# A chip-wide transformer kernel: where the first cross attention's input loads are requested

## The chip, the cores and the metric

One Trainium2 chip, all 8 NeuronCores of it; each core runs the same program on its own share of the tokens, and the cores exchange nothing. The time is that of the slowest core, in microseconds (us) of the device, and each kernel is run several times. The engines of a core are TensorE (PE, with PEld for its weight loads), VectorE (DVE), ScalarE (ACT), GpSimd (POOL) and SyncE (SP), which here only issues the DMA transfers and waits on semaphores.

## The reference, cut to what matters

Four transformer layers follow one another on x, 4 sequences of 1024 tokens with 320 features; the context has 64 tokens of 192 features per sequence. Only the first layer, a gated cross attention with 8 heads of 40 features over three groups of 16 context tokens, is touched:

```python
q = _heads(hidden_states @ w_q, n_heads)                       # 8 heads of 40
z_anat = _attend(q, _heads(anat_tok @ w_k, n_heads), _heads(anat_tok @ w_v, n_heads), scale)
z_dis = _attend(q, _heads(dis_tok @ w_k_dis, n_heads), _heads(dis_tok @ w_v_dis, n_heads), scale)
z_delta = _attend(q, _heads(delta_tok @ w_k_dis, n_heads), _heads(delta_tok @ w_v_dis, n_heads), scale)
z = ANAT_GATE * z_anat + DIS_GATE * z_dis + DELTA_SCALE * z_delta   # 0.5, 0.5, 1.0
out = z.transpose(0, 2, 1, 3).reshape(hidden_states.shape[0], -1, DM)
out = out @ w_out + b_out
return out + residual
```

The three token groups have 16 context tokens each, and `_attend` is scores, softmax and the product with the values. Then come a quantised self attention with cross attention and feed forward, a second such block and a last cross attention.

## The kernel before, in words

**The whole.** `program` runs stages one after the other. A stage is made of blocks; a block holds one program for each engine (`@block.sync` is SP's), and all the engines meet at its end before the next block's programs start. The first layer is `layer0` (line 165). Every core computes it for all 4 sequences, that is 32 tiles (NT) of 128 tokens, since its later self attention needs them. After it come `prepare_norm` and `project_qkv` of the stage s1q, which read all of `nc.X` and the weights that `following.load` requests.

**The first block of layer0, the folds** (lines 203 to 273). SP requests, with 14 DMAs, the context turned (`ctxT`), four key and value weights (`wkv`), the turned query weight `wqT` in two pieces (lines 209 and 210), the output weight `wo` (line 211) and the bias `bo` (line 212), and then waits until the last two have landed (`o_loaded`). TensorE projects keys and values (line 235), ScalarE copies them (line 261), VectorE (keys) and GpSimd (values) spread them by heads (line 199). Then TensorE makes 12 products of the query weight with the keys (line 250, they wait for `q_loaded` and `k_blocked`) and 12 of the values with the output weight (line 252), and ScalarE copies each out of a ring of four PSUM banks (line 268). What is left in SBUF is `wqk` and `vwo`: x times `wqk` gives the scores at once, and the probabilities times `vwo` the output.

**The second block of layer0, the attention** (lines 287 to 437). It goes over the 32 tiles, two by two (16 pairs, PAIRS). For a pair, SP loads the turned input: `xT[:, j]` (256 KB, line 300) and two pieces of `xT_rest` (32 KB each, line 302), j being k % 2, so there are two buffers; from pair 2 on SP first waits until the pair two before it was used (`scored` at k - 1). After the three loads of pair 1, SP issues `load_x(0)`, `load_x(1)` (1280 KB each, line 291: x for the residual sum, a sequence each, into `nc.X`) and `following.load(sp)`: 11 DMAs of the next stage's gain, shift and query, key and value weights (lines 118, 121, 126 and 698). After pair 2 come `load_x(2)` and `load_x(3)`. All of these are in one queue, in the order in which SP issues them.

TensorE's order is written out by hand: in round n it turns the weighted exponentials of tile n - 3 (`turn`, line 335), scores a pair when n is even (`scores`, lines 322 and 326: 8 whole matmuls and 4 on half the rows; they wait for `xT_loaded[j]`) and makes the output of tile n - 4 (`out`, line 344). VectorE does in round n: `weigh(n - 1)` (sum, reciprocal, gate, product: lines 401 to 407), `centre(n)` (largest and subtraction: lines 390 and 395; it waits for `scored`), `add(n - 4)` (line 416, with `x_loaded` for the first tile of a sequence) and the statistics of tile n - 5 (lines 447 and 449). ScalarE copies the turned tile n - 3 (line 367) and then takes the exponential of tile n (line 360). GpSimd adds the bias (line 436). Line 378 is a small memset with which VectorE begins the block.

In numbers of pairs: `centre(4)`, the first work of VectorE on pair 2, stands behind `weigh(3)`; `scores(2)` stands behind `turn(1)` on TensorE, which needs `weigh(1)` and ScalarE's copy of tile 0, and that copy stands behind the exponential of tile 2.

Of the kernel before, what the change touches and what calls it, by code (L numbers as in the profile page):

```python
# [23 lines left out]
P = 128  # L24
B, S, D = 4, 1024, 320
NT, TB = B * S // P, S // P
# [88 lines left out]
def load_rows(eng, tile, dram, sem, width, chunks=CHUNKS):  # L115

    whole = len(chunks) - 1
    eng.dma_start(tile[:, 0:whole, 0:width],
                  dram[0:whole * P].rearrange("(c p) n -> p c n", p=P)).then_inc(sem, 16)
    first, size = chunks[-1]  # L120
    eng.dma_start(tile[0:size, whole, 0:width], dram[first:first + size]).then_inc(sem, 16)
# [40 lines left out]
PAIRS = NT // 2  # L162

def layer0(nc, A, st, following):
# [8 lines left out]
    arena = Arena(nc.arena)  # L174
# [7 lines left out]
    c_loaded, q_loaded, o_loaded, x_loaded = st.sem("c_loaded"), st.sem("q_loaded"), st.sem("o_loaded"), [  # L182
        st.sem(f"x_loaded{q}") for q in range(B)]
# [2 lines left out]
    ring = st.ps("ring", [P, 4, 512])  # L186
    names = ["w_k", "w_k_dis", "w_v", "w_v_dis"]

    token_blocks = [slice(1, 2), slice(0, CK // KG0, CK // KG0 - 1)]
    groups = [slice(0, 1), slice(1, 3)]  # L190
    dims = slice(0, HD)

    def spread_heads(eng, blk, which):

        shape = [HD, H2 * G0 * B, 2, KG0]
        src = kvT[dims, which].rearrange("p j g n -> p (j g n)").rearrange("p (m k) -> p m k", k=KG0).unsqueeze(2).broadcast_to(shape)
        mask = nc.mask40[dims].unsqueeze(1).unsqueeze(3).broadcast_to(shape)
        dst = blk[dims].rearrange("p j g b n -> p (j g b n)").rearrange("p (m a k) -> p m a k", a=2, k=KG0)
        return eng.tensor_tensor(dst, src, mask, ALU.mult)
# [3 lines left out]
    with nc.Block() as block:  # L203
        @block.sync
        def _(sp):
            load_rows(sp, nc.ctxT, A["ctxT"], c_loaded, B * CK, CCHUNKS)
            for i in range(4):
                load_rows(sp, wkv[i], A["L0_" + names[i]], w_loaded[i], D, CCHUNKS)
            sp.dma_start(wqT[dims, :, 0:D], A["L0_w_qT"].rearrange("(j p) n -> p j n", p=HD)).then_inc(q_loaded, 16)
            sp.dma_start(wqT[dims, :, D:DP], A["L0_w_qT"][:, 2 * P:D].rearrange("(j p) n -> p j n", p=HD)).then_inc(q_loaded, 16)  # L210
            sp.dma_start(wo[dims], A["L0_w_out"].rearrange("(j p) n -> p j n", p=HD)).then_inc(o_loaded, 16)
            sp.dma_start(bo[:], A["L0_b_out"].partition_broadcast(P)).then_inc(o_loaded, 16)
            sp.wait_ge(o_loaded, 32)

        @block.gpsimd
        def _(pool):
            pool.memset(nc.ctxT[64:P, 1, :], 0.0).then_inc(padded, 1)
            for i in range(4):
                pool.memset(wkv[i][64:P, 1, :], 0.0).then_inc(padded, 1)
            pool.wait_ge(copied, 4)  # L220
            spread_heads(pool, vblk, 1).then_inc(v_blocked, 1)

        @block.tensor
        def _(pe):
            pe.wait_ge(c_loaded, 32)
            pe.wait_ge(padded, 5)

            for i in range(4):
                n = groups[i % 2].stop - groups[i % 2].start
                pe.wait_ge(w_loaded[i], 32)  # L230
                for j in range(H2):
                    out = ring[dims, i, j * P:j * P + n * B * KG0].rearrange("p (g b k) -> p g b k", g=n, b=B)
                    for c in range(2):
                        tokens = nc.ctxT[:, c, :].rearrange("p (b a k) -> p a b k", b=B, k=KG0)[:, token_blocks[i % 2]]
                        last = nc.tensor.matmul(out, wkv[i][:, c, j * HD:(j + 1) * HD], tokens, start=c == 0, stop=c == 1)
                last.then_inc(projected, 1)

            pe.wait_ge(q_loaded, 32)
            for f, (what, b, m) in enumerate(FOLDS):
                n = 4 + f  # L240
                pe.wait_ge(copied, n - 3)
                if f == 0:
                    pe.wait_ge(k_blocked, 1)
                if f == 3 * B:
                    pe.wait_ge(v_blocked, 1)
                    pe.wait_ge(o_loaded, 32)
                for j in range(H2):
                    if what == "k":
                        out = ring[:, n % 4, 0:W0].rearrange("p (g h) -> p g h", g=G0)[:, :, j * HKEYS:(j + 1) * HKEYS]
                        last = nc.tensor.matmul(out, wqT[dims, j, m * P:(m + 1) * P], kblk[dims, j, :, b, :], start=True, stop=True)  # L250
                    else:
                        last = nc.tensor.matmul(ring[j * HKEYS:(j + 1) * HKEYS, n % 4, 0:D], vblk[dims, j, m, b, :], wo[dims, j, :],
                                                start=True, stop=True)
                last.then_inc(projected, 1)

        @block.scalar
        def _(act):
            for i in range(4):
                n = groups[i % 2].stop - groups[i % 2].start
                act.wait_ge(projected, i + 1)  # L260
                act.activation(kvT[dims, i // 2, :, groups[i % 2], :],
                               ring[dims, i, :].rearrange("p (j g n) -> p j g n", j=H2, n=B * KG0)[:, :, 0:n, :],
                               ACT.Copy).then_inc(copied, 1)
            for f, (what, b, m) in enumerate(FOLDS):
                n = 4 + f
                act.wait_ge(projected, n + 1)
                dst = wqk[:, m, b, :] if what == "k" else vwo[:, b, m, :]
                act.activation(dst, ring[:, n % 4, 0:W0 if what == "k" else D], ACT.Copy).then_inc(copied, 1)

        @block.vector  # L270
        def _(dve):
            dve.wait_ge(copied, 2)
            spread_heads(dve, kblk, 0).then_inc(k_blocked, 1)

    xT, xT_rest = arena.sb([P, 2, 2, 2 * P]), arena.sb([P, 2, P])
    e = arena.sb([P, 4, W0])
    peT = arena.sb([P, 2, W0])
    top, tot, inv, gated = (st.sb(n, [P, 2, NS0]) for n in ("top", "tot", "inv", "gated"))
    gates = st.sb("gates", [P, NS0])
    summed_x = arena.sb([P, 2, D])  # L280
    ps_s, ps_t, ps_o = ring, st.ps("ps_t", [P, 512]), st.ps("ps_o", [P, 2, 512])
    xT_loaded = [st.sem(f"xT_loaded{j}") for j in range(2)]
    (scored, topped, centred, exped, totalled, inverted, gatesd, weighted, turned, turn_copied, outed,
     added, biased, stat_made, gates_set) = (st.sem(n) for n in (
         "scored", "topped", "centred", "exped", "totalled", "inverted", "gatesd", "weighted", "turned",
# [1 line left out]
    with nc.Block() as block:  # L287
        @block.sync
        def _(sp):
            def load_x(q):  # L290
                sp.dma_start(nc.X[:, q * TB:(q + 1) * TB, :], A["x"][q * S:(q + 1) * S].rearrange("(t p) d -> p t d", p=P)
                             ).then_inc(x_loaded[q], 16)

            for k in range(PAIRS):
                j = k % 2
                if k >= 2:

                    sp.wait_ge(scored, k - 1)
                cols = A["xT"][:, k * 2 * P:(k + 1) * 2 * P]
                sp.dma_start(xT[:, j], cols[0:2 * P].rearrange("(c p) n -> p c n", p=P)).then_inc(xT_loaded[j], 16)  # L300
                for i in range(2):
                    sp.dma_start(xT_rest[64 * i:64 * i + 64, j, :], cols[2 * P:D, i * P:(i + 1) * P]).then_inc(xT_loaded[j], 16)
                if k == 1:
                    load_x(0)
                    load_x(1)
                    following.load(sp)
                if k == 2:
                    load_x(2)
                    load_x(3)

        @block.tensor
        def _(pe):
# [1236 lines left out]
def self_attention_1(nc, A, scratch, cross):  # L1549

    Pd, Cd = scratch["ints"], scratch["shifts"]
    with Stage(nc, "s1") as keepst:
# [9 lines left out]
        with Stage(nc, "s1x") as xst:  # L1562
            nc.X = xst.sb("X", [P, NT, D])
            weights = QkvWeights(xst, A, "L1_ln1_g", "L1_ln1_b", "L1_Wq1", "L1_Wk1", "L1_Wv1")
            with Stage(nc, "l0") as st:
                layer0(nc, A, st, weights)
            with Stage(nc, "s1q") as st:
                prepare_norm(nc, st, NT)
                project_qkv(nc, st, weights, qk, vall, absmax, scratch["x"])
# [1251 lines left out]
```

## Time and profile before

| | |
|---|---|
| median of 3 runs | 2615.58 us (2612.58 to 2618.04) |
| the profiled execution, its own time | 2610.52 us |
| its span on the slowest core (core 5) | 2608.7 us; the other cores 2592.2 to 2608.3 us |
| the folds, on core 5 | 9 to 34.8 us |
| the attention of layer0, on core 5 | 35.1 to 178 us |
| DMA in the span | 113.96 MB, 44 GB/s in the mean |
| VectorE, TensorE, ScalarE busy | 72%, 83%, 66% of the span |

All times in a trace are counted from the start of that core's span. The times of a profiled execution stand against its own 2610.52 us and not against the median. "SPq" rows are SP issuing a DMA; how long such a row is says how long the issue took, not the transfer.
### The profile page before, as it was taken

How to read it: one execution, taken by the hardware profiler on the slowest of the kernel's cores; microseconds unless marked ns; L12 is line 12 of the kernel's file. 1: busy time of each engine (PE TensorE's matmuls, PEld its weight loads, DVE VectorE, ACT ScalarE, POOL GpSimd, SP SyncE). 2: the span in 40 equal slices, each digit the busy share in tenths (PEclk: the TensorE clock that was granted, in tenths of full speed). 3: DMA queues.
4: the chain of work that ended last, by engine and by line, in shares of the span. 5: the costliest groups of instructions: out<-in, count | busy, mean ns of one | idle time of the engine just before them, and what ended most of it. 6: DMA issues, size and time to landing. Idle time of an engine off the chain costs nothing. (4 is left out here: it accounts for less than half of the span.)

```text
span 2608.7 us, 26204 instructions; the slowest of 8 cores (2592.2 to 2608.7 us)
## 1 busy us (share of the span) xinstructions
PE 2167.0 (83%) x8414; PEld 786.8 (30%) x8414; DVE 1872.5 (72%) x2698; ACT 1729.3 (66%) x2622; POOL 403.4 (15%) x389
## 2 busy tenths in 40 slices
PE   6989939999999999959899899986438988986796
PEld 4657721111111111112234343334013352222343
DVE  1973329999999999967899899985873123773414
ACT  2224419999999999979989999990953102562202
POOL 0210032111111340010010100101960013011001
PEclk8999965555555555579999999998558998897798
DMA  5121021221211221122222222210233005203000
GB/s 154 51 79 38 1 51 31 49 41 29 49 28 29 52 41 26 23 54 39 38 34 34 50 38 54 34 26 20 81 92 95 0 1 100 50 13 99 16 0 10
DMA packets 61791, 113.96 MB, mean 44 GB/s; under 512 B 14492, under 2 KB 46300, under 8 KB 56636
## 3 DMA queue, kind: packets, MB, share of 16 engines
q1 hardware_dynamic: 61656, 112.31, 20.3%
q8 instruction: 67, 1.10, 0.2%
q14 instruction: 68, 0.56, 0.1%
HBM read 78.22 MB, written 26.12 MB: 40 GB/s over the span
## 5 line engine op out<-in xcount | busy, mean ns | idle before, releaser
L973 PE MATMUL s1m_ps_rows<-s1m_mks,s1m_mqs 48*128 48x512 bf16 x1280 | 659.0, 617 | 103.5 <-DMA s1m_mks<-ints 39.5
L984 DVE TENSOR_REDUCE s1r_ntops<-s1m_ps_rows 128x1 f32<-128x1024 f32 x640 | 724.1, 1212 | 23.2 <-PE s1m_ps_rows L973 23.2
L990 ACT ACTIVATE s1m_ps_rows<-s1m_ps_rows,s1r_ntops 128x1024 f32<-128x1024 f32 x640 | 698.3, 1091 | 28.8 <-DVE s1r_ntops L984 28.8
L1363 ACT ACTIVATE s1a_w<-s1a_ps_keys 128x1024 f32<-128x1024 f32 x640 | 594.7, 1101 | 26.6 <-PE s1a_ps_keys L1261 21.6
L1378 DVE TENSOR_SCALAR s1a_wq<-s1a_w 128x1024 bf16<-128x1024 f32 x640 | 436.1, 708 | 71.2 <-ACT s1a_w L1363 68.1
L1261 PE MATMUL s1a_ps_keys<-s_arena 128*128 128x512 bf16 x1280 | 373.9, 386 | 26.0 <-ACT s1a_w L1363 16.2
L973 PEld LDWEIGHTS s1m_ps_rows<-s1m_mks,s1m_mqs 48*128 48x128 bf16 x1280 | 83.0, 108 | 679.0 <-ACT s1m_ps_rows L990 617.2
L1275 PE MATMUL s1a_ps_z<-s1a_wq,s1a_vs 128*32 128x512 bf16 x1280 | 128.1, 391 | 34.1 <-DVE s1a_zs L1384 21.3
L1261 PEld LDWEIGHTS s1a_ps_keys<-s_arena 128*128 128x128 bf16 x1280 | 91.8, 98 | 182.2 <-ACT s1a_w L1363 99.9
L2703 DVE TENSOR_REDUCE s2a_halves<-s2a_ps_m 128x1 f32<-128x512 f32 x160 | 102.1, 686 | 47.7 <-PE s2a_ps_m L2590 46.9
L990 ACT ACTIVATION_READ_ACCUMULATOR s1m_ps_rows<-s1m_ps_rows,s1r_ntops 128x1 f32 x640 | 124.3, 194 | 0.0
L1768 DVE SCALAR_TENSOR_TENSOR f_inner<-f_ps_a,w_b,f_act_g 128x512 f32<-128x512 f32 x30 | 22.5, 751 | 130.7 <-ACT f_act_g L1741 130.7
L2670 ACT ACTIVATE s2a_w<-s2a_ps_s 128x1024 f32<-128x1024 f32 x80 | 78.7, 1025 | 42.8 <-PE s2a_ps_s L2609 42.7
L1741 ACT ACTIVATE f_act_g<-f_ps_g,w_b 128x512 f32<-128x512 f32 x30 | 20.7, 690 | 121.2 <-PE f_ps_a L1703 121.2
L805 ACT ACTIVATE s1q_xT<-s1q_ps_t,s1x_shift,s1x_gain 128x128 f32<-128x128 f32 x96 | 37.1, 458 | 88.3 <-PE s1q_ps_t L761 88.3
L2323 PE MATMUL k1s_ps_s<-s_arena,k1s_q_int 128*128 128x512 bf16 (+1 forms) x96 | 43.4, 544 | 61.8 <-ACT k1s_q_int L2335 61.8
L916 POOL TENSOR_SCALAR s_arena<-s_arena,s_inv 128x1024 f32<-128x1024 f32 x19 | 21.1, 1113 | 428.1 <-DMA ints<-s1m_stage 418.5
L360 ACT ACTIVATE s_arena<-s_arena 128x384 f32<-128x384 f32 x32 | 16.8, 525 | 105.9 <-DVE s_arena L395 105.9
L1275 PEld LDWEIGHTS s1a_ps_z<-s1a_wq,s1a_vs 128*32 128x32 bf16 x1280 | 33.2, 92 | 173.8 <-issue 79.9
L781 PE MATMUL s1q_ps<-s1q_xT,s1x_wqk 128*128 128x256 f32 x320 | 79.2, 395 | 3.1 <-ACT s1q_xT L805 1.7
L2590 PE MATMUL s2a_ps_m<-s2a_ks,s2a_qs 96*128 96x512 bf16 x160 | 62.9, 424 | 15.3 <-DVE s2a_halves L2703 11.5
L735 DVE TENSOR_SCALAR s1q_xn<-s1x_X,meanvar,rstd 128x320 f32<-128x320 f32 x64 | 21.3, 377 | 75.1 <-PE s1q_ps_t L761 74.8
(300 smaller groups left out, 2899.5 us busy)
## 6 DMA issues: line engine op xcount, KB each, us to landing
s_arena<-ints SPq DMA_DIRECT2D x120, 128.0 KB, 10.5
ints<-s1m_stage SPq DMA_DIRECT2D x12, 768.0 KB, 6.9
s1m_mqs<-ints SPq DMA_DIRECT2D x60, 128.0 KB, 3.8
s1m_mks<-ints SPq DMA_DIRECT2D x60, 128.0 KB, 5.6
s1x_X<-in_x_dram SPq DMA_DIRECT2D x4, 1280.0 KB, 12.3
x<-s1x_X SPq DMA_DIRECT2D x4, 1280.0 KB, 10.2
s_arena<-s1a_zs SPq DMA_DIRECT2D x80, 64.0 KB, 2.3
exps<-k1s_e SPq DMA_DIRECT2D x8, 640.0 KB, 3.0
```

The source lines that it names most:

```text
L781: nc.tensor.matmul(out, left(slice(0, P), c), right(slice(0, P), c), start=c == 0, stop=False)
L973: last = nc.tensor.matmul(ps[:, m % 4, c * 512:(c + 1) * 512], qs[n % 2][:, h, t * P:(t + 1) * P], ks[n % 2][:, h, c * 512:(c + 1) * 512], ...
L984: dve.tensor_reduce(ntops[:, m:m + 1], ps[:, m % 4, :], AX_X, ALU.max, negate=True).then_inc(topped, 1)
L990: act.activation(ps[:, m % 4, :], ps[:, m % 4, :], ACT.Exp, bias=ntops[:, m:m + 1], accum_out=sums[:, m:m + 1]).then_inc(exped, 1)
L1261: last = nc.tensor.matmul(ps_s[:, m % SB, a * 512:(a + 1) * 512], ks[n % 2][:, h, kt * P:(kt + 1) * P], qs[n % 2][:, h, qh * 512:(qh + 1) ...
L1275: last = nc.tensor.matmul(ps_z[32 * h:32 * h + 32, :], vs[:, n % 2, h, kt, :], wq[:, (2 * step + h // 2) % 6, (h % 2) * 512:(h % 2 + 1) * ...
L1363: act.activation(w[:, n % 4, :], ps_s[:, n % SB, :], ACT.Exp).then_inc(exped, 1)
L1378: dve.tensor_scalar(wq[:, n % 6, :], w[:, n % 4, :], MAGIC, MAGIC, ALU.add, ALU.subtract).then_inc(rounded, 1)
L2323: last = nc.tensor.matmul(ps_s[:, n % 2, c * 512:c * 512 + nh * CK], q_int[0:kc, n % 2, c, :], kblk[0:kc, c, n // TB, 0:nh, :].rearrange(" ...
L2590: nc.tensor.matmul(ps_m[:, m % 2, :], qs[g % NB][0:nr, h, t * P:(t + 1) * P], ks[g % NB][0:nr, h, half * 512:(half + 1) * 512], start=True ...
L2670: act.activation(w[:, 2 * (kt % 2) + p, :], ps_s[:, p, :], ACT.Exp, scale=float(DH) ** -0.5).then_inc(exped, 1)
L2703: dve.tensor_reduce(halves[:, g % 2].rearrange("p n a -> p (n a)")[:, m:m + 1], ps_m[:, m % 2, :], AX_X, ALU.max).then_inc(h_topped, 1)
```

## The change

The buffers `xT` and `xT_rest` and their semaphores are declared ahead of the first block, in the same order within the arena, so their places in memory stay the same. The loads of pairs 0 and 1 and of the first two sequences of x are issued by SP in the folds' block, right behind `bo` and ahead of its wait for `o_loaded`. In the second block SP starts with pair 2; `load_x(2)` and `load_x(3)` now follow pairs 3 and 5, and `following.load` follows pair 8. The other engines' programs are the same.

```diff
--- before.py
+++ after.py
@@ -186,6 +186,21 @@
     ring = st.ps("ring", [P, 4, 512])
     names = ["w_k", "w_k_dis", "w_v", "w_v_dis"]
 
+    xT, xT_rest = arena.sb([P, 2, 2, 2 * P]), arena.sb([P, 2, P])
+    xT_loaded = [st.sem(f"xT_loaded{j}") for j in range(2)]
+
+    def load_pair(sp, k):
+
+        j = k % 2
+        cols = A["xT"][:, k * 2 * P:(k + 1) * 2 * P]
+        sp.dma_start(xT[:, j], cols[0:2 * P].rearrange("(c p) n -> p c n", p=P)).then_inc(xT_loaded[j], 16)
+        for i in range(2):
+            sp.dma_start(xT_rest[64 * i:64 * i + 64, j, :], cols[2 * P:D, i * P:(i + 1) * P]).then_inc(xT_loaded[j], 16)
+
+    def load_x(sp, q):
+        sp.dma_start(nc.X[:, q * TB:(q + 1) * TB, :], A["x"][q * S:(q + 1) * S].rearrange("(t p) d -> p t d", p=P)
+                     ).then_inc(x_loaded[q], 16)
+
     token_blocks = [slice(1, 2), slice(0, CK // KG0, CK // KG0 - 1)]
     groups = [slice(0, 1), slice(1, 3)]
     dims = slice(0, HD)
@@ -210,6 +225,10 @@
             sp.dma_start(wqT[dims, :, D:DP], A["L0_w_qT"][:, 2 * P:D].rearrange("(j p) n -> p j n", p=HD)).then_inc(q_loaded, 16)
             sp.dma_start(wo[dims], A["L0_w_out"].rearrange("(j p) n -> p j n", p=HD)).then_inc(o_loaded, 16)
             sp.dma_start(bo[:], A["L0_b_out"].partition_broadcast(P)).then_inc(o_loaded, 16)
+            for k in range(2):
+                load_pair(sp, k)
+            load_x(sp, 0)
+            load_x(sp, 1)
             sp.wait_ge(o_loaded, 32)
 
         @block.gpsimd
@@ -272,14 +291,12 @@
             dve.wait_ge(copied, 2)
             spread_heads(dve, kblk, 0).then_inc(k_blocked, 1)
 
-    xT, xT_rest = arena.sb([P, 2, 2, 2 * P]), arena.sb([P, 2, P])
     e = arena.sb([P, 4, W0])
     peT = arena.sb([P, 2, W0])
     top, tot, inv, gated = (st.sb(n, [P, 2, NS0]) for n in ("top", "tot", "inv", "gated"))
     gates = st.sb("gates", [P, NS0])
     summed_x = arena.sb([P, 2, D])
     ps_s, ps_t, ps_o = ring, st.ps("ps_t", [P, 512]), st.ps("ps_o", [P, 2, 512])
-    xT_loaded = [st.sem(f"xT_loaded{j}") for j in range(2)]
     (scored, topped, centred, exped, totalled, inverted, gatesd, weighted, turned, turn_copied, outed,
      added, biased, stat_made, gates_set) = (st.sem(n) for n in (
          "scored", "topped", "centred", "exped", "totalled", "inverted", "gatesd", "weighted", "turned",
@@ -287,26 +304,14 @@
     with nc.Block() as block:
         @block.sync
         def _(sp):
-            def load_x(q):
-                sp.dma_start(nc.X[:, q * TB:(q + 1) * TB, :], A["x"][q * S:(q + 1) * S].rearrange("(t p) d -> p t d", p=P)
-                             ).then_inc(x_loaded[q], 16)
-
-            for k in range(PAIRS):
-                j = k % 2
-                if k >= 2:
-
-                    sp.wait_ge(scored, k - 1)
-                cols = A["xT"][:, k * 2 * P:(k + 1) * 2 * P]
-                sp.dma_start(xT[:, j], cols[0:2 * P].rearrange("(c p) n -> p c n", p=P)).then_inc(xT_loaded[j], 16)
-                for i in range(2):
-                    sp.dma_start(xT_rest[64 * i:64 * i + 64, j, :], cols[2 * P:D, i * P:(i + 1) * P]).then_inc(xT_loaded[j], 16)
-                if k == 1:
-                    load_x(0)
-                    load_x(1)
+            for k in range(2, PAIRS):
+
+                sp.wait_ge(scored, k - 1)
+                load_pair(sp, k)
+                if k in (3, 5):
+                    load_x(sp, k // 2 + 1)
+                if k == 8:
                     following.load(sp)
-                if k == 2:
-                    load_x(2)
-                    load_x(3)
 
         @block.tensor
         def _(pe):
```

## Rows read from the trace of the kernel before

**Rows 1.** Page part 1: busy us (share of the span) x instructions

```profile
PE 2167.0 (83%) x8414; PEld 786.8 (30%) x8414; DVE 1872.5 (72%) x2698; ACT 1729.3 (66%) x2622; POOL 403.4 (15%) x389
```

**Rows 2.** Windows: PE, PEld, DVE, ACT, POOL busy; PEclk, DMA share, GB/s

```profile
34.80:65.78 30.98, 17.08 (x43) 8.23 (x44) 10.71 (x27) 2.87 (x7) 0.00 (x0) 0.67 0.92 254
65.78:171.00 105.22, 104.24 (x420) 64.13 (x421) 97.95 (x249) 25.90 (x57) 24.16 (x28) 1.00 0.15 40
```

**Rows 3.** Waits, start of layer0: who for whom, total us, times, longest

```profile
DVE l_top L390 <- PE l_ring L326: 17.0, 2, 9.6
...
SPq L203 <- PEq L203: 16.7, 1, 16.7
```

**Rows 4.** Timeline (start us, us, engine line op), folds to attention

```profile
33.59 0.72 PE L252 MATMUL l_ring<-s_arena 80*32 80x320 f32 x8
...
35.08 0.40 SPq L300 DMA_DIRECT2D s_arena<-in_xT_dram  x1
35.15 0.13 DVE L378 MEMSET l_gates<- 128x8 f32 x3 [18.61 <-PEq L203]
```

**Rows 5.** Timeline, TensorE and VectorE on the first and third pair

```profile
38.44 5.42 PE L322 MATMUL l_ring<-s_arena 128*128 128x384 f32 x8 [4.13 <-DMA s_arena<-in_xT_dram]
...
44.83 0.56 DVE L390 TENSOR_REDUCE l_top<-l_ring 128x24 f32<-128x384 f32 x1 [9.55 <-PE l_ring L326]
...
57.77 0.56 DVE L407 TENSOR_TENSOR s_arena<-s_arena,l_gated 128x384 f32<-128x384 f32 x1
...
60.01 4.88 PE L322 MATMUL l_ring<-s_arena 128*128 128x384 f32 x8 [5.37 <-DMA s_arena<-in_xT_dram]
...
65.78 0.56 DVE L390 TENSOR_REDUCE l_top<-l_ring 128x24 f32<-128x384 f32 x1 [7.45 <-PE l_ring L326]
```

**Rows 6.** Timeline, TensorE between the second and third pair's scores

```profile
48.33 0.55 PE L335 MATMUL l_ps_t<-ident,s_arena 128*128 128x128 f32 x3
...
53.77 0.88 PE L335 MATMUL l_ps_t<-ident,s_arena 128*128 128x128 f32 x3 [4.89 <-ACT s_arena L367]
```

**Rows 7.** Timeline, the steady state, two pairs following one another

```profile
69.66 2.75 PE L322 MATMUL l_ring<-s_arena 128*128 128x384 f32 x8
...
73.30 0.56 DVE L390 TENSOR_REDUCE l_top<-l_ring 128x24 f32<-128x384 f32 x1
...
77.17 2.75 PE L322 MATMUL l_ring<-s_arena 128*128 128x384 f32 x8
```

**Rows 8.** Windows, columns as in group 2: TensorE's clock

```profile
34.40:38.40 4.00, 0.00 (x0) 0.00 (x0) 0.13 (x3) 0.41 (x1) 0.00 (x0) 0.80 0.33 90
...
36.80:43.70 6.90, 5.26 (x8) 2.52 (x8) 0.00 (x0) 0.00 (x0) 0.00 (x0) 0.51 0.79 192
...
50.48:64.10 13.62, 4.96 (x10) 2.77 (x11) 6.29 (x15) 1.81 (x4) 0.00 (x0) 0.50 1.05 299
```

**Rows 9.** Folds: second piece of the query weight, and what needs it

```profile
9.82 0.46 SPq L210 DMA_DIRECT2D s_arena<-in_L_w_qT_dram  x1
...
s_arena<-in_L_w_qT_dram SPq DMA_DIRECT2D x1, 80.0 KB, 6.4
...
16.75 8.34 PEld L250 LDWEIGHTS l_ring<-s_arena 80*128 80x128 f32 x74
```

**Rows 10.** DMA issues at 35, 36.7 and 38.4 us, us to landing; third pair's issue

```profile
s_arena<-in_xT_dram SPq DMA_DIRECT2D x1, 256.0 KB, 2.6
...
s_arena<-in_xT_dram SPq DMA_DIRECT2D x1, 256.0 KB, 3.1
...
s1x_X<-in_x_dram SPq DMA_DIRECT2D x1, 1280.0 KB, 10.2
...
51.17 0.57 SPq L300 DMA_DIRECT2D s_arena<-in_xT_dram  x1
```

**Rows 11.** Windows, columns as in group 2: bytes moved in the folds

```profile
11.30:18.20 6.90, 6.90 (x64) 6.90 (x64) 1.75 (x1) 2.23 (x5) 0.47 (x1) 1.00 0.73 161
18.20:34.40 16.20, 16.11 (x182) 12.36 (x180) 0.00 (x0) 10.47 (x24) 2.27 (x1) 1.00 0.00 1
```

## The prediction, on record before the changed kernel ran

> **What bounds the kernel now.** The page's first part shows no engine full over the whole span: TensorE 83%, VectorE 72%, ScalarE 66% [rows 1]. So the question is not which engine is busiest but what ends the waits in the stretch that the diff touches, the start of layer0. I took the stretch in windows: from 34.80 to 65.78 us VectorE works 10.71 us of 30.98, while the 16 DMA engines are 92% busy; from 65.78 to 171 us it works 97.95 of 105.22, with DMA at 15% [rows 2]. So the attention of layer0 is VectorE's own pace, except at its start. The waits tell who holds it there: VectorE's line 390 waits 17.0 us for the scores in two waits [rows 3], and in the timeline both stand behind an input load: 9.55 us ahead of 44.83 (TensorE started on pair 0 at 38.44, released by the DMA) and 7.45 us ahead of 65.78 (TensorE started on pair 2 at 60.01, again released by the DMA) [rows 5]. Meanwhile SP, which requests these loads, stood in the folds' block for 16.7 us with nothing to do but meet the other engines at its end [rows 3], and the DMA engines moved nothing from 18.20 to 34.40 us [rows 11].
>
> **The first stall.** The change asks for pairs 0 and 1 behind `bo`, at about 11.3 us, since the issue at 9.82 took 0.46 [rows 9] and two more like it follow. Now TensorE has its input when the second block begins. When is that? The first instructions of the block on SP and VectorE are at 35.08 and 35.15 [rows 4]; TensorE's is hidden by its wait, and I take 35.15. From there to VectorE's start is a pair's scores. At full clock that takes 73.30 - 69.66 = 3.64 us [rows 7]; in the cold start before it took 44.83 - 38.44 = 6.39 [rows 5]. Which one? TensorE's last fold product ends at 34.31 [rows 4], and the mean clock of 34.40 to 38.40 was 0.80, that is full for the first 2.4 us, to 36.8, though TensorE did nothing [rows 8]. The new gap is 0.84 us, so I take full clock: VectorE starts at 35.15 + 3.64 = 38.79, **6.04 us earlier**. With 6.39 it would be 41.54 and 3.29. No end of the range is above 6.04, as the block doesn't begin earlier.
>
> **The second stall.** Before, pair 2 was issued at 51.17 [rows 10], though its buffer was free when VectorE began on pair 0's scores at 44.83 [rows 5]: SP was still pushing two x loads and the 11 of `following.load` into a full queue. Now SP has nothing ahead of pair 2 and issues it at about 38.8; its three issues take some 1.7 us and a landing 2.6 [rows 10], so it is there at 43.1 if the queue is empty. Is it? Pairs 0 and 1 and two x loads are 3.28 MB. If they moved at the folds' 161 GB/s [rows 11] from 18.2 us on, they are done at 38.6, and at the 254 GB/s of [rows 2] at 31.1.
> What is late next is TensorE's order: `scores(2)` stands behind `turn(1)`, which ended at 53.77 + 0.88 = 54.65 [rows 6], 9.82 us after VectorE's start, a chain of VectorE and ScalarE work that the change leaves alone. So `scores(2)` starts at 38.79 + 9.82 = 48.61. TensorE idles there from about 42.9 to 47.7, as it did from 48.88 to 53.77 [rows 6], and as then (clock 0.50 from 50.48 [rows 8]) its clock will fall. In the row of before, scores that began cold took 65.78 - 60.01 = 5.77 us to VectorE [rows 5], and the clock rose 4.1 us after they began (64.10 [rows 8]). Now `turn(1)` wakes TensorE 0.88 us ahead of them, so the rise comes 0.88 us earlier in them, which at double speed saves half, 0.44: 5.33 us. VectorE gets pair 2 at 53.94. Its own work is done at 57.77 + 0.56 = 58.33 before [rows 5], 13.50 us after its start, so at 52.29. Of the 7.45 us of stall some 1.65 stay, by TensorE's clock: **5.80 us** come back here. Bounds: fully warm scores leave no stall (7.45); fully cold ones 5.77, that is 5.36.
>
> **The rest of the diff.** DMA beside VectorE costs nothing that shows: its line 390 took 0.56 us at 44.83, with the queue full, and 0.56 at 73.30 [rows 5, 7]. `load_x(2)`, behind pair 3, is issued at some 44 us and at 254 GB/s gone in 5.2 us, ahead of pair 4 at 54. A pair is asked for 11.4 us ahead of its use (two periods of 77.17 - 69.66 = 7.51 less the scores' 3.6 [rows 7]) and needs 1.7 + 2.6. `following.load` behind pair 8 adds 11 issues of 0.46 to 0.57 [rows 9, 10], 6 us; with pair 8's own 1.7 that is within 0.2 us of a period, so pair 9 is asked for hardly late, with 7 us to spare. Its weights are used at 171 us or later and asked for by 92. These edits: 0. What is queued behind the new loads in the first block is only SP's wait for `o_loaded`, whose cover is the 16.7 us above.
> The cost is at the folds. The second piece of the query weight lands at 9.82 + 6.4 = 16.22 and the products that need it start at 16.75 [rows 9]. Does a filled queue behind it slow it? Pair 1's big load took 3.1 us with 2.6 MB issued right behind, where pair 0's took 2.6 [rows 10]. By this nearest row 0.5 us, just inside the 0.53 of slack: 0. The far end is the slower case below.
> The Trainium skill, page "DMA: Bandwidth & Descriptors", section "Latency and other measured facts", puts an access to HBM at 0.2 us in the mean and 2 us at high load; an estimate by that page lets the piece land 1.8 us later and the folds start 1.3 us later, which would make the whole 10.5 us and the time 2605.1.
>
> **Sum.** 6.04 + 5.80 = 11.84 us. The profiled execution took 2610.52 us, so one like it should take 2598.7; the median shown, 2615.58, is 5.06 above it for reasons that no edit here touches, so the median goes to **2603.7**. Bounds of the sum: 6.04 + 7.45 = 13.5 and 3.29 + 5.36 = 8.65.
>
> **Rivals.**
> - *TensorE cold at the block's start* (the gap, or a late first instruction, counts after all): 8.65 to 9.2 us, 2606.7. Against it the 2.4 us of full clock in idleness. 0.08.
> - *Pair 2 still late:* the 3.28 MB are still in the queue when TensorE wants pair 2. Then the second stall stays and only 6.04 come, 2609.5. It begins when 3.6 MB need longer than 18.2 to 48.6 us, below 118 GB/s; the least that a busy stretch shows is 161 [rows 11], but there the other cores were less greedy. 0.05.
> - *The gain is given back:* layer0 ends earlier, and a later stage starts into something slower, or the block's end waits for the loads: 2615.6. Nothing in the rows shows such a wait. 0.04.
> - *Slower:* the new loads share the queue with the query weight in place of standing behind it. At 11.3 us 1.11 MB of weights are still to come (161 GB/s for 6.9 us [rows 11]); with 3.28 MB more all land together at 28.6 us (at 254 GB/s) to 38.6 (at 161). The folds would start 11.85 to 21.8 us late against 11.84 won: 2615.6 to 2625.6, middle 2620.6. It decides from a landing after 28.6. Against it: pair 1's 3.1 us with 2.6 MB behind, which under sharing would have been near the 10.2 of the x load [rows 10]. 0.03.
> That page's section "Queues, rings and completion order" says that each engine takes a ring's descriptors in order, though writes may finish out of order; by that rule the weight keeps its place, and pair 1's landing agrees.
>
> **How the numbers follow.** The forecast, 0.80, has 10.5 to 13.5 us. The shown runs spread over 5.5 us, so I add some 2 to each side: 2602.1 - 2 = 2600 below; above, the cold case is taken in, 2606.9 + 2.5 = 2609.5. A measurement here tells a change of 0.2%, 5.2 us, from none. Faster: 0.80 + 0.08 + half of pair 2's case = 0.90; same: the rest of it and the gain given back, 0.07; slower 0.03.
>
> **What would show it.** In the changed profile: TensorE's line 322 first at about 35.2, at full clock; VectorE's line 390 first at 38.8; the wait of pair 2 released by TensorE and not by DMA, and under 2.5 us; the line 250 still at 16.75; DMA busy from 18 to some 31 us; each later mark of layer0 about 12 us earlier, and the later stages as long as before. The forecast is wrong if line 250 starts later than 18, if line 322 waits for DMA on any pair, or if layer0 ends less than 8 us earlier.

## The result, and the profile after

The changed kernel takes 0.9952 of the time before, with a 95% interval of 0.9935 to 0.997: 2615.66 us become about 2603.1. The profiled execution took 2602.2 us, its slowest core 2600.4 us; that is 8.3 us below the profiled one of before and not 12.6, mainly because that one lay 5 us under its own median. Runs in which the cores of one die (0 to 3 or 4 to 7) show a lower clock are left out of every ratio and average, and where a profiled execution had that on cores 4 to 7, its numbers below are those of cores 0 to 3 unless all eight are named.

The page's first part hardly differs [rows 1], so the change is not in the work:

```profile
PE 2165.4 (83%) x8414; PEld 786.4 (30%) x8414; DVE 1871.6 (72%) x2698; ACT 1728.2 (66%) x2622; POOL 402.5 (15%) x389
```

The waits of the start of layer0 (who for whom, total us, times, longest), on core 7, where all rows of after come from; line 395 is what was line 390, 327 was 322, and SP's line 218 was 203:

```profile
PE l_ps_t L340 <- ACT s_arena L372: 4.9, 1, 4.9
DVE l_top L395 <- PE l_ring L331: 4.8, 2, 3.6
...
PE l_ring L327 <- PEq L218: 0.8, 1, 0.8
...
SPq L218 <- PEq L218: 17.6, 1, 17.6
```

In place of the DMA there is now TensorE ahead of VectorE, with 4.8 us in two waits in place of 17.0 [rows 3], and SP still has 17.6 us to spare in the folds' block. The timeline (start us, us, engine line op) shows both stalls:

```profile
36.47 2.82 PE L327 MATMUL l_ring<-s_arena 128*128 128x384 f32 x8 [0.81 <-PEq L218]
36.50 0.13 DVE L383 MEMSET l_gates<- 128x8 f32 x3 [18.61 <-PEq L218]
...
40.17 0.37 SPq L196 DMA_DIRECT2D s_arena<-in_xT_dram  x1
40.25 0.56 DVE L395 TENSOR_REDUCE l_top<-l_ring 128x24 f32<-128x384 f32 x1 [3.63 <-PE l_ring L331]
...
49.18 0.87 PE L340 MATMUL l_ps_t<-ident,s_arena 128*128 128x128 f32 x3 [4.89 <-ACT s_arena L372]
...
49.84 4.18 PE L327 MATMUL l_ring<-s_arena 128*128 128x384 f32 x8
...
53.18 0.56 DVE L412 TENSOR_TENSOR s_arena<-s_arena,l_gated 128x384 f32<-128x384 f32 x1
...
54.91 0.56 DVE L395 TENSOR_REDUCE l_top<-l_ring 128x24 f32<-128x384 f32 x1 [1.18 <-PE l_ring L331]
```

TensorE scores pair 0 from 36.47, right at the block's start, and VectorE follows at 40.25, 3.75 us after its own first instruction; before it was 9.68 [rows 4, 5]. Pair 2 is asked for at 40.17. Its scores wait for no load: they follow the turning that began at 49.18, and VectorE, done with its own work at 53.18 + 0.56 = 53.74, gets them 1.18 us later. Windows, with the columns of [rows 2]:

```profile
36.40:38.80 2.40, 2.33 (x7) 1.44 (x8) 0.13 (x3) 0.00 (x0) 0.00 (x0) 1.00 0.00 0
...
44.30:49.10 4.80, 0.00 (x0) 0.00 (x0) 3.48 (x8) 1.42 (x3) 0.00 (x0) 0.67 0.53 102
49.20:53.90 4.70, 4.70 (x11) 2.71 (x11) 3.71 (x10) 0.90 (x2) 0.00 (x0) 0.62 0.77 242
...
36.40:54.91 18.51, 13.56 (x43) 6.96 (x44) 10.70 (x27) 2.85 (x6) 0.00 (x0) 0.82 0.45 106
54.91:160.00 105.09, 104.11 (x419) 64.09 (x420) 97.78 (x249) 25.72 (x57) 24.12 (x28) 1.00 0.24 65
```

The clock is full in the first scores. In the gap of 4.8 us TensorE does nothing and its clock falls (0.67 in the mean), so pair 2's scores begin at the lower level (0.62 in the mean). The start of the attention now takes 18.5 us with 10.70 us of VectorE's work, in place of 31 with 10.71, and the steady part, the same 249 instructions of VectorE, takes 105.1, as before [rows 2].

The folds:

```profile
9.81 0.47 SPq L225 DMA_DIRECT2D s_arena<-in_L_w_qT_dram  x1
...
18.10 10.80 PEld L269 LDWEIGHTS l_ring<-s_arena 80*128 80x128 f32 x96
...
s_arena<-in_L_w_qT_dram SPq DMA_DIRECT2D x1, 80.0 KB, 6.2
...
18.00:30.00 12.00, 12.00 (x116) 11.44 (x118) 0.00 (x0) 6.68 (x14) 2.74 (x1) 1.00 0.90 261
30.00:34.40 4.40, 4.40 (x70) 2.08 (x65) 0.00 (x0) 3.59 (x9) 0.00 (x0) 1.00 0.05 16
```

The second piece of the query weight lands 6.2 us after its issue on this core (6.4 before [rows 9]). The means over the eight cores are 6.59 us in this execution and 6.36 before, and 6.30 in experiment 8, the changed kernel again. 3 MB move from 18 to 30 us, where nothing moved [rows 11].

One core's times hide the scatter between cores, so this table gives means over all eight (us from each core's start). "Folds" is TensorE's first fold product, "block 2" VectorE's first instruction of the second block, "VectorE pair 0" and "pair 2" its first work on those scores, and "end" the start of the reciprocal that follows layer0 (line 463 before):

```
kernel                     folds  block 2  VectorE pair 0  wait for pair 2  VectorE pair 2   end
before                     17.14   35.44       45.50            6.82            65.82      182.66
changed                    17.50   35.81       39.56            1.46            54.51      171.23
changed, again             17.40   35.70       39.45            1.31            54.26      170.98
only pairs 0 and 1 early   17.47   35.77       39.52            9.16            62.18      179.04
only later loads spread    17.47   35.77       46.25            1.38            61.12      177.85
changed, extra matmuls     16.99   35.29       39.04            0               52.45      168.69
all loads in the folds     17.43   41.23       47.20            1.21            61.90      178.62
```

### The profile page after: what moved, and what is told of

Same layout as the page of the kernel before. It is cut to its first block and busy times, and to the rows that moved or that the text cites. A ratio compares the mean times of both kernels' runs of the same rounds, so it can differ in the third digit from the quotient of the medians.

```text
span 2600.4 us, 26204 instructions; the slowest of 8 cores (2591.3 to 2600.4 us)
## 1 busy us (share of the span) xinstructions
PE 2165.4 (83%) x8414; PEld 786.4 (30%) x8414; DVE 1871.6 (72%) x2698; ACT 1728.2 (66%) x2622; POOL 402.5 (15%) x389
```

## The experiments

**1. Half of the change: pairs 0 and 1 early, the rest as before.** The edits here and below are made in the changed kernel unless said otherwise. In experiments 1 to 3 the first lines are in the folds' block, those behind the dots in the second.

```diff
             for k in range(2):
                 load_pair(sp, k)
-            load_x(sp, 0)
-            load_x(sp, 1)
...
+            load_x(sp, 0)
+            load_x(sp, 1)
+            following.load(sp)
             for k in range(2, PAIRS):
...
+                if k == 2:
+                    load_x(sp, 2)
+                    load_x(sp, 3)
```

> Only the first half of the move: pairs 0 and 1 are asked for in the folds' block, while x 0 and 1 and the next stage's weights are issued at the start of the second block and x 2 and 3 behind pair 2, as before. Two stalls, one cause each (mine): the first stall is gone, VectorE's first work on scores comes 3.7 us after the block's start and not 9.7. But SP now pushes its 13 big loads from 35.1 us on, they took 12.75 us before, so pair 2 is issued at about 47.8 and there at 55 to 57, and VectorE's wait for it grows from 7.1 us to 8.5 to 10. Layer0 ends 3 to 5 us earlier than in the kernel before, about 2611.5 us. Rival (the edits add up, each with its own stall): second stall unchanged at 7 us, layer0 6 us earlier, 2609.6.

Measured: layer0 ends 3.6 us earlier (179.04), in the range of the first theory; the wait for pair 2 is 7.0 to 10.8 us, 9.16 in the mean. The time of the slowest core, 0.9971 of before (0.9928 to 1.0013), leaves open whether anything was won. The mean of the eight cores' spans, which scatters less, is 3.7 us shorter than that of the kernel before on this chip (2602.9 against 2606.6), as much as in layer0. Core 0, SP's issues and then TensorE and VectorE:

```profile
36.34 1.01 SPq L201 DMA_DIRECT2D s1x_X<-in_x_dram  x2
...
49.51 0.59 SPq L196 DMA_DIRECT2D s_arena<-in_xT_dram  x1
...
53.10 0.56 DVE L412 TENSOR_TENSOR s_arena<-s_arena,l_gated 128x384 f32<-128x384 f32 x1
...
56.95 5.49 PE L327 MATMUL l_ring<-s_arena 128*128 128x384 f32 x8 [6.98 <-DMA s_arena<-in_xT_dram]
...
63.63 0.56 DVE L395 TENSOR_REDUCE l_top<-l_ring 128x24 f32<-128x384 f32 x1 [9.97 <-PE l_ring L331]
```

Beside the kernel before, VectorE is 6 us earlier and then waits longer: SP, from 36.34 on, needs 13 us for the x loads and the next stage's 11 issues, and pair 2 is issued at 49.51.

**2. The other half: only the later loads spread.**

```diff
-            for k in range(2):
-                load_pair(sp, k)
-            load_x(sp, 0)
-            load_x(sp, 1)
             sp.wait_ge(o_loaded, 32)
...
+            for k in range(PAIRS):
+                if k >= 2:
+                    sp.wait_ge(scored, k - 1)
+                load_pair(sp, k)
+                if k == 1:
+                    load_x(sp, 0)
+                    load_x(sp, 1)
```

> Only the second half: pairs 0 and 1, then x 0 and 1, are issued at the start of the second block as before; x 2 and 3 follow pairs 3 and 5 and the next stage's weights pair 8. Mine: the first stall stays (VectorE's first scores 9.7 us after the block's start), pair 2 is issued as soon as pair 0's scores are made and is there ahead of TensorE's own turn at it, so VectorE's wait for pair 2 falls from 7.1 to about 1.6 us, released by TensorE's clock; layer0 ends 5.8 us earlier, about 2609.8 us. Rival (it is the two x loads ahead of pair 2 that hold it, not SP's further issues): the wait stays at 4 to 7 us and the gain is 0 to 3 us.

Measured: first stall as before, the wait for pair 2 1.38 us in the mean, layer0 ends 4.8 us earlier (5.8 expected), 0.9977 of before (0.9963 to 0.9992), some 6 us. The wait is near the 1.6 us expected, and the rival's 4 to 7 us did not come. On core 0:

```profile
38.78 5.35 PE L326 MATMUL l_ring<-s_arena 128*128 128x384 f32 x8 [4.54 <-DMA s_arena<-in_xT_dram]
...
45.02 0.37 SPq L196 DMA_DIRECT2D s_arena<-in_xT_dram  x1
45.10 0.56 DVE L394 TENSOR_REDUCE l_top<-l_ring 128x24 f32<-128x384 f32 x1 [9.88 <-PE l_ring L330]
...
54.65 4.17 PE L326 MATMUL l_ring<-s_arena 128*128 128x384 f32 x8
...
59.71 0.56 DVE L394 TENSOR_REDUCE l_top<-l_ring 128x24 f32<-128x384 f32 x1 [1.13 <-PE l_ring L330]
```

Pair 2 is issued at 45.02, with both x loads ahead of it, and TensorE starts its scores at 54.65 without a DMA wait. So the next stage's 11 loads ahead of pair 2 made the second stall, and the two x loads alone did not. Two things go with these 11 loads: SP's time to issue them and their bytes in the queue. Before, pair 2's issue came 6.3 us after its buffer was free, and its scores began another 8.84 us after the issue (51.17 to 60.01 [rows 5, 10]), while some 4.3 us would do with an empty queue, an estimate from three issues and one landing [rows 10]. The runs do not part the two. The halves of the change alone give 3.6 + 4.8 = 8.4 us, together 11.4: the early input needs the later loads out of the way.

**3. Are the x loads needed early?**

```diff
             for k in range(2):
                 load_pair(sp, k)
-            load_x(sp, 0)
-            load_x(sp, 1)
...
+            load_x(sp, 0)
+            load_x(sp, 1)
             for k in range(2, PAIRS):
```

> Pairs 0 and 1 in the folds' block, x 0 and 1 at the start of the second block, everything later as in the changed kernel. Mine: x 0 and 1 keep the queue busy from 35.8 to 46, pair 2 lands at about 48, just ahead of TensorE's turn to score it at 49: wait for pair 2 of 1.4 to 2.5 us, layer0 ends 0 to 1 us later than in the changed kernel, 2603.5 us. It was the next stage's weights and SP's blocked issues, not the x loads, that made pair 2 late. Rival (the x loads have to be early): wait of 4 us or more.

A miss on half of the cores. On cores 0 to 3 the waits are 4.93, 1.12, 0.79 and 4.59 us, and layer0 ends 1.8 us later than in the changed kernel (172.8 against 171.0 in the mean of these cores) and not 0 to 1. The time is 0.9956 (0.9927 to 0.9985), not to be told from the changed kernel's. Core 0:

```profile
36.66 1.00 SPq L201 DMA_DIRECT2D s1x_X<-in_x_dram  x2
40.40 0.37 SPq L196 DMA_DIRECT2D s_arena<-in_xT_dram  x1
40.81 3.27 SPq L198 DMA_DIRECT2D s_arena<-in_xT_dram  x2
...
53.68 4.33 PE L327 MATMUL l_ring<-s_arena 128*128 128x384 f32 x8 [3.39 <-DMA s_arena<-in_xT_dram]
...
58.91 0.56 DVE L395 TENSOR_REDUCE l_top<-l_ring 128x24 f32<-128x384 f32 x1 [4.93 <-PE l_ring L331]
```

Pair 2 is asked for 3.7 us after the x loads, and on this core its two small issues take 3.27 us in place of 1.10; its scores start 3.39 us late. In experiment 2 the queue had more time for the x loads, 6.7 us to pair 2's issue, as TensorE started late and at half clock. Which cores wait has a pattern that I had not looked for. It is one of each two neighbours (0 and 1, 2 and 3, 4 and 5, 6 and 7), the one whose x loads began to move later. From 38 to 39 us cores 1, 2, 4 and 6 moved 344 to 396 GB/s and later waited 0.79 to 2.34 us for pair 2; cores 0, 3, 5 and 7 moved 0, 67, 193 and 177 GB/s and waited 4.16 to 4.93 us. That the neighbours compete is a reading of this one execution; no run tests it. The x loads in the folds are thus worth little on four cores and some 3 us on the other four.

**4. The slower rival: the new loads ahead of the query weight.**

```diff
+            for k in range(2):
+                load_pair(sp, k)
+            load_x(sp, 0)
+            load_x(sp, 1)
             sp.dma_start(wqT[dims, :, 0:D], A["L0_w_qT"].rearrange("(j p) n -> p j n", p=HD)).then_inc(q_loaded, 16)
...
-            for k in range(2):
-                load_pair(sp, k)
-            load_x(sp, 0)
-            load_x(sp, 1)
             sp.wait_ge(o_loaded, 32)
```

> The changed kernel, but pairs 0 and 1 and x 0 and 1 are issued ahead of the query weight, not behind the bias. If a queue serves its loads in their order (mine), the query weight now stands behind 3.28 MB: the folds start 11 to 20 us later than 17.0, near 28 to 37, and layer0 ends 1 us earlier to 8 us later than in the kernel before: 2615 to 2624 us. If loads in flight share the engines whatever their order (the slower rival of the prediction), the place does not matter: folds at 17.4 as in the changed kernel and 2603 us.

Measured: 1.0069 of before (1.0036 to 1.0102), 18 us slower. The folds start at 30.9 to 32.9 us, 14.7 later, within what was expected, so the place in the queue decides and the rival of shared engines falls. But layer0 ends at 204.7 us in the mean of cores 0 to 3, some 22 us later than before and not 1 earlier to 8 later. Core 2, TensorE's first fold and two windows (columns as in [rows 2]):

```profile
32.77 5.44 PE L269 MATMUL l_ring<-s_arena 80*128 80x96 f32 x24 [14.79 <-DMA s_arena<-in_L_w_qT_dram]
...
17.50:32.70 15.20, 0.49 (x5) 0.26 (x3) 0.00 (x0) 0.59 (x1) 2.75 (x1) 0.65 0.86 209
32.70:67.30 34.60, 33.76 (x192) 25.10 (x192) 0.00 (x0) 11.14 (x24) 0.00 (x0) 0.50 0.01 2
```

The folds take 34.6 us in place of 18.3: TensorE idled for the query weight, its clock fell to half, and it stayed there through all of the folds. Pair 0's scores then begin at half clock too, and VectorE gets them 6.4 us after the second block's start and not 3.75.

**5. Is that the clock?** The kernel of experiment 4, with extra matmuls behind the projections:

```diff
+            for i in range(32):
+                nc.tensor.matmul(ps_warm[:, 0:B * CK], nc.ident[:], nc.ctxT[:, 0, :], start=True, stop=True)
             pe.wait_ge(q_loaded, 32)
```

> The kernel with the early loads ahead of the query weight, which lost 17 us more than its late folds explain, its folds at half clock for 34.6 us in place of 18.4. Here TensorE makes 32 extra matmuls (128x256 fp32, into a PSUM bank that nothing reads) while it waits for the query weight. If the excess is the clock that fell in that wait (mine): granted clock 1.0 through the folds, folds from 32 to 50 us, layer0 ends at about 186 us (209.8 there, 182.7 before the change), 2619 us. Rival (the folds are slowed by something else that the loads bring): folds stay at 34 us.

On six cores as expected: full clock, second block at 49.5 to 50.8, layer0 ends at 184.6 to 186.2 us. Core 3:

```profile
17.50:31.50 14.00, 14.00 (x68) 12.36 (x67) 0.00 (x0) 0.59 (x1) 2.74 (x1) 1.00 0.90 221
31.50:49.80 18.30, 17.49 (x194) 13.77 (x192) 0.00 (x0) 11.13 (x24) 0.00 (x0) 1.00 0.00 1
```

On two cores the wait outlasted the extra work and their clock fell. Core 7, whose query weight came at 32.9:

```profile
17.50:32.90 15.40, 13.41 (x63) 11.45 (x61) 0.00 (x0) 0.22 (x1) 2.74 (x1) 1.00 0.87 210
32.90:67.10 34.20, 33.30 (x193) 24.68 (x193) 0.00 (x0) 11.14 (x24) 0.00 (x0) 0.51 0.00 1
```

On core 5, the other one, TensorE waited only 0.39 us behind its extra work. The granted clock was still 1.00 to 34.5 us, 2.5 us into the folds, then fell to 0.50 with TensorE busy without a break, and the folds took 32 us. Why so short a wait was enough here, where 0.81 us ahead of pair 0's scores cost the changed kernel nothing, stays open.

The time is that of the slowest core, so the ratio stayed at 1.0061 (1.0024 to 1.0098). With 40 extra matmuls:

> As the kernel with extra matmuls during the wait for the query weight, but 40 of them and not 32, so that they last to about 34.7 us, past the latest landing seen (33.0). There six cores kept full clock (second block at 50 us) and two, where the wait outlasted the extra work, fell to half clock (64 and 67 us). Mine (the clock decides it): all eight cores at full clock, folds from 34.8 to 53.2 us, second block at 53.2, layer0 ends at 188.7 us on every core, 6 us after the kernel before: 2622 us in fast runs, 12 to 15 us below the one without extra matmuls (2635.5 to 2641). Rival: some cores still take 34 us for the folds.

All eight cores at full clock: folds 18.3 us, layer0 ends at 187.2 to 188.6 us. So in the trace the excess of experiment 4 is the clock. The time alone would not show it: the ratio is 1.0046 (0.9996 to 1.0096), about 12 us slower than before and not 6. Only the fastest run, 2619.26 us, lies where it was expected; the others took 2629 to 2644, on a chip on which the kernel before, too, took 2610 to 2642.

**6. What is left of the second stall.** The extra matmuls stand in TensorE's loop of the second block:

```diff
+                if n == 3:
+                    for i in range(7):
+                        nc.tensor.matmul(ps_warm[:, 0:W0], nc.ident[:], wqk[:, 0, 0, :], start=True, stop=True)
                 if n < NT and n % 2 == 0:
                     scores(n // 2)
```

> The changed kernel with 7 extra matmuls (128x384 fp32, into a PSUM bank that nothing reads) between the turning of tile 0 and of tile 1, where TensorE idles 4.9 us. If what is left of the second stall is TensorE's clock (mine): granted clock 1.0 through pair 2's scores, 8 matmuls in 2.8 us and not 4.2 to 5, VectorE's wait for pair 2 falls from a mean of 1.5 us to 0.3 or less, layer0 ends 1 to 1.6 us earlier than in the changed kernel, 2602 us, which the timing alone will not tell. Rival (the chain of copy and turning, or the load, holds it): the wait stays at 1 to 2 us at full clock.

The wait is gone on all eight cores: VectorE goes straight from its own work to pair 2. Layer0 ends at 168.69 us, 133.4 us after the second block's start in place of 135.4. Some 1.5 us of these 2.0 are won up to pair 2, and the rest right behind it, where VectorE's wait for the output of tile 0 is 0.18 us in place of 0.65. Core 3, the clock of the gap and of the scores:

```profile
44.00:49.00 5.00, 4.63 (x17) 2.67 (x16) 3.90 (x10) 1.14 (x3) 0.00 (x0) 1.00 0.76 156
49.00:54.00 5.00, 5.00 (x20) 2.74 (x19) 4.06 (x10) 1.14 (x3) 0.00 (x0) 1.00 0.64 204
```

The time is 0.996 (0.995 to 0.997), no better than the changed kernel's. Beside each other on one more chip:

> The changed kernel with 7 extra matmuls ahead of pair 2's scores, beside the changed kernel itself: layer0 ends 2.0 us earlier on each core (168.7 against 171.0), and if nothing later takes it back the ratio to the kernel before is 0.0008 lower than the changed kernel's, which 5 rounds hardly tell.

> The changed kernel, for comparison on the same chip: ratio to the kernel before 0.995, layer0 ends at 171 us.

Measured: 0.9964 (0.9921 to 1.0008) and 0.9982 (0.9932 to 1.0032). The second, the changed kernel, was expected at 0.995; its interval holds that and also no gain at all. On cores 0 to 3 layer0 ends 133.4 us after the second block's start in the first and 135.2 in the second. The 2 us stand in the trace; whether they reach the end stays open.

**7. All loads in the folds.**

```diff
-            load_x(sp, 0)
-            load_x(sp, 1)
+            for q in range(B):
+                load_x(sp, q)
+            following.load(sp)
             sp.wait_ge(o_loaded, 32)
```

> All four x loads and the next stage's weights go into the folds' block too, 7.2 MB in place of 3.3 MB. Mine: the folds still start at 17.4 us, since all of it stands behind the query weight, but SP cannot issue so much: before, it was let go of its 13th issue with some 1.7 MB still outstanding. At 192 to 254 GB/s it is done at 38 to 46 us, and the block ends for all engines only then. So VectorE begins the second block 2 to 10 us later than 35.8, pair 2 is then in time (wait of 1.5 us as in the changed kernel), and layer0 ends at 173 to 181 us in place of 171.2: 2605 to 2613 us. Rival (SP's issues hold no block, only pair 2 is late behind them): second block at 35.8, wait for pair 2 of 4 us or more.

Measured: second block at 38.8 to 42.4 us (41.23), layer0 ends at 178.62 us, 0.997 of before (0.9936 to 1.0004). SP on core 0:

```profile
17.02 12.40 SPq L201 DMA_DIRECT2D s1x_X<-in_x_dram  x4
29.46 3.68 SPq L126 DMA_DIRECT2D s1x_gain<-in_L_ln_g_dram  x1
...
40.43 0.60 SPq L700 DMA_DIRECT2D s1x_wv<-in_L_Wv_dram  x1
47.42 0.38 SPq L196 DMA_DIRECT2D s_arena<-in_xT_dram  x1
```

The four x issues alone take 12.4 us, the last of the next stage's is over at 41.0, and the block ends then for every engine. VectorE's first scores come 5.97 us after that and not 3.75: TensorE had idled since the folds and its clock had fallen (0.62 from 41.7 to 47 us on core 0), which I had not expected. Against the changed kernel 7.4 us are lost for loads that nobody needed yet.

**8. The changed kernel again.**

> The changed kernel once more, beside the others: layer0 ends at 171 to 172 us, the wait for pair 2 is 1 to 2 us released by TensorE, ratio to the kernel before 0.9955 with an interval below 0.998.

Measured: 0.9942 (0.9913 to 0.9972), layer0 ends at 170.98 us, the wait is 1.31 us in the mean. As expected.

## Why the prediction was right, and where not

*First stall, 6.04 us:* right. VectorE's first scores come 3.75 us after the second block's start, and before they came 10.06 us after it (means of eight cores): 6.31 us won. TensorE kept full clock over the gap of 0.81 us. That the block starts it at once, which I could only take, is shown (36.47 beside VectorE's 36.50).

*Second stall, 5.80 us:* right in cause and near in size. From VectorE's first scores to its work on pair 2 it took 20.32 us and takes 14.95: 5.37. What is left was put down to TensorE's clock, 1.65 us; it is 1.46, and experiment 6 removes it by keeping the clock. Experiment 2 shows that the next stage's 11 loads ahead of pair 2 made this stall; the prediction named SP's issuing of them, which is not parted from their bytes. The two terms of the sum hold only for both moves together: experiment 1, the early pairs alone, won 3.6 us and not 6.04.

*Folds, 0 us:* right. In the changed kernel the folds start 0.36 us later than before, but just as late (17.47) in experiment 2, which puts nothing into their block, so this is scatter. The query weight's landing was not slower either: over the changed kernel and its repeats in experiments 8 and 6 it took 6.59, 6.30 and 6.45 us in the mean of eight cores, and 6.36 before. One sign of being wrong, line 250 starting later than 18 us, did come: the folds start at 18.77 us on core 5 and 18.20 on core 7. It was set within the scatter, as two cores of experiment 2 start them at 18.05 and 18.03. The estimate by the page of the Trainium skill "DMA: Bandwidth & Descriptors", section "Latency and other measured facts", which let the weight land 1.8 us later under load, was not borne out here. Moving the loads ahead of the weight cost 14.7 us (experiment 4), and leaving them behind cost none. The Trainium skill, page "DMA: Bandwidth & Descriptors", section "Queues, rings and completion order", has each engine take a ring's descriptors in their order; these two runs agree.

*The rest at 0:* right in the changed kernel; no pair waits for a DMA. But I gave the x loads' place no weight of its own, and experiment 3 shows that it is worth some 3 us on half of the cores.

*Sum:* 11.84 us were forecast; layer0 ends 11.4 us earlier, and the time falls by 12.6 (7.8 to 17.0), to 2603.1 us where 2603.7 was forecast. That the two differ by only 0.6 us is in part luck, since the measurement leaves 9 us of room and the deviations of the two stalls, +0.3 and -0.4, nearly cancel. Nothing was given back later: on the chip of experiment 8 the mean of the eight cores' spans is 12.8 us shorter than before (2594.3 against 2607.1).

*What missed:* the price of the slower rival, 2615.6 to 2625.6 us. It counts only the folds' late start, by which folds 14.7 us late would cost 2.9 us. When such a delay was made, by the loads' place in the queue (experiment 4), it cost 18 us (9 to 27), because a wait that long also halves TensorE's clock: 16.3 us more in the folds and 2.7 in pair 0's scores. The rival had little chance and the forecast did not rest on it.

## What to carry to other kernels

When an engine waits for a load, look at what the issuing queue did meanwhile, not only at the transfer: here the next stage's 11 issues, in a full queue, held back the issue of a 320 KB load by 6 us, and moving them cost nothing. Put the input that the next block needs first behind the last load that the present block needs. Ahead of that load it did much more harm here than coming late, and more than the queue takes while the block runs makes the block longer. Price a new wait of TensorE with its clock as well: what follows it may run at half speed far beyond the wait.

## What the runs showed of the hardware

- After TensorE idled some 15 us, the folds stayed at 1.2 GHz (granted clock 0.50) for all of their 34.6 us, though one product followed the other. The attention's scores that came next brought the clock back: in experiment 4, on core 2, it was 0.50 to 72 us and 1.00 from 74, pair 0's scores having begun at 67.4. Kept busy up to their start, the same folds ran at 2.4 GHz throughout, 18.3 us.
- A wait of 0.39 us ahead of the folds was followed by the same fall, 2.5 to 3 us into them (experiment 5, core 5), while the changed kernel's 0.81 us ahead of pair 0's scores left the clock at 1.00.
- SP took 12.4 us to issue four x loads of 1280 KB each, while the queue moved 3.05 MB (experiment 7, core 0), where two took 1.49 us in the changed kernel. So the full queue held the issuing engine itself, and through the block's end all the others.
- Loads of the same size issued at nearly the same time moved at very different rates on neighbouring cores: 344 GB/s on core 1 and none on core 0 from 38 to 39 us, 393 on core 2 and 67 on core 3 (experiment 3). The three loads of pair 2 behind them took 1.5 us to issue on core 1 and 3.7 us on core 0.
